# Two attention stages with routed experts: masks, maxima products and ring banks in another order on TensorE

### What is the reference?

```python
x = x + attn_a(layernorm(x))   # causal, ALiBi: softmax(q k^T/4 + alibi) v, 16 heads of 16
x = x + ffn(layernorm(x))      # 32 experts, top 6 of 4 groups, plus a shared expert
x = x + attn_b(layernorm(x))   # k and v through a latent of 64; scores times decay
x = x + ffn(layernorm(x))

# attn_b
scores = einsum('bhqd,bhkd->bhqk', qh, k_rec) / sqrt(d)
scores = scores * exp(-0.01 * abs(t[:, None] - t[None, :]))
out = einsum('bhqk,bhkd->bhqd', softmax(scores), v_rec)
return out @ W_o
```

### What does the change do?

In each duo the first pair of scores is made, then half of the duo's maxima products, then the second pair, then the other products but the last, then the weighing of the duo before, then the last product, and only then the stages. Each head's mask follows its own scores. At a round's edge, from the third round on, the ring carries for each of its banks the wait of its last user in the round before, in place of waits for all of them ahead of the round's first product. In attention a, the load of the batch after next stands ahead of the load of the sum and of the stores of the halves in SyncE's queue.

```diff
+    def carry(self, plan, freed):
+        for i, each in enumerate(freed):
+            self.held[(len(plan) - len(freed) + i) % len(self.banks)] = each
...
                 if not first:
                     load_stack(n, 3)
+                if more and owed is None:
+                    load_x(n + 2)
                 if not first:
                     load_sum(n - 1)
                 if not last:
                     store_halves(n + 1)
-                if more and owed is None:
-                    load_x(n + 2)
...
-            def scores(n, g, d):
+            def scores(n, g, d, pair):
...
-                if d == 0:
+                if d == 0 and pair == 0:
                     pe.wait_ge(m_in, 16 * NMI * (G * n + g + 1))
-                for pair in range(2):
-                    pe.wait_ge(p_ready, NP2 * n + UNITS * g + 2 * d + pair + 1)
-                    for hh in range(2):
-                        h = 2 * pair + hh
-                        nc.tensor.matmul(sbank[pair][:, hh, q0:q1], kst[g][:, h, kb * P:(kb + 1) * P],
-                                         qst[f][g][:, h, q0:q1], start=True, stop=False)
-                    for hh in range(2):
-                        mm = nc.tensor.matmul(sbank[pair][:, hh, kb * P:(kb + 1) * P], identb[:],
-                                              maskb[:, f, :], start=False, stop=True)
-                    mm.then_inc(s_mm, 1)
+                pe.wait_ge(p_ready, NP2 * n + UNITS * g + 2 * d + pair + 1)
+                for hh in range(2):
+                    h = 2 * pair + hh
+                    nc.tensor.matmul(sbank[pair][:, hh, q0:q1], kst[g][:, h, kb * P:(kb + 1) * P],
+                                     qst[f][g][:, h, q0:q1], start=True, stop=False)
+                    mm = nc.tensor.matmul(sbank[pair][:, hh, kb * P:(kb + 1) * P], identb[:],
+                                          maskb[:, f, :], start=False, stop=True)
+                mm.then_inc(s_mm, 1)
...
+            def left_by(key, n):
+                if key[0] == "p1":
+                    return p1_max, HG * TB * (G * n + key[1]) + key[2] + 1
+                return {"rrank": (rank_read, n), "rdown": (radded, 2 * n - 1 + key[1])}[key[0]]
...
-                        scores(n, g, d)
+                        scores(n, g, d, 0)
                         if g == d == 0:
-                            pe.wait_ge(p1_max, NP1 * n + HG * TB * 2)
-                            pe.wait_ge(on_ready, G * n - 1) if not first else pe.wait_ge(ml_ready, 1)
+                            if first or second:
+                                pe.wait_ge(p1_max, NP1 * n + HG * TB * 2)
+                                pe.wait_ge(on_ready, G * n - 1) if second else pe.wait_ge(ml_ready, 1)
+                            else:
+                                plan = plan_round(*KINDS[2])
+                                ring.carry(plan, [left_by(key, n - 1) for key in plan[-3:]])
                             if second:
                                 pe.wait_ge(r_in, 128)
                                 pe.wait_ge(before_cast, 1)
-                            elif not first:
-                                pe.wait_ge(radded, 2 * (n - 1))
-                        for r, i in tiles(g, d, last):
+                        some = tiles(g, d, last)
+                        half = len(some) // 2
+                        for r, i in some[:half]:
+                            pass1(ring, n, r, i)
+                        scores(n, g, d, 1)
+                        for r, i in some[half:-1]:
+                            pass1(ring, n, r, i)
+                        if d:
+                            weigh(n, g, d - 1)
+                        elif not (first and g == 0):
+                            weigh(n, g - 1, ND - 1)
+                        for r, i in some[half:][-1:]:
                             pass1(ring, n, r, i)
                         if moves_max(g, d, last):
                             transpose_max(ring, n, g + 1)
                         for name, r in stages(g, d, *kind):
                             stage(ring, n, name, r)
-                        if d:
-                            weigh(n, g, d - 1)
-                        elif not (first and g == 0):
-                            weigh(n, g - 1, ND - 1)
```

### Where does the old version spend its time?

How to read it: one execution, slowest core, us unless ns; L and a number is a source line. 1 busy time by engine, 2 the same in 40 slices (tenths; PEclk the granted TensorE clock), 3 DMA queues, 4 the chain that set the end, 5 groups by cost and what they waited for, 6 DMA issues and landing times. The chain is left out here.

```text
span 2913.0 us, 54407 instructions
## 1 busy us (share of the span) xinstructions
PE 2376.5 (82%) x15044; PEld 1618.5 (56%) x15045; DVE 1606.2 (55%) x5714; ACT 1202.2 (41%) x2439; POOL 926.0 (32%) x985
## 2 busy tenths in 40 slices
PE   4998888889874999954799988888899983999970
PEld 2555544545544999942445544444455542899970
DVE  4655554554643666653465655555465633566647
ACT  2333222223312666650354444343445531666650
POOL 0003213213334666631101404040412333566650
PEclk7998888888986999975899989998899996999995
DMA  6435335335367666658565656473745448766659
GB/s 156 106 101 147 98 100 150 95 98 150 100 227 238 189 190 189 189 180 183 123 132 122 180 111 176 96 190 84 202 111 138 117 151 273 225 190 191 189 173 368
DMA packets 294497, 467.99 MB, mean 161 GB/s; under 512 B 36169, under 2 KB 196057, under 8 KB 294313
## 3 DMA queue, kind: packets, MB, share of 16 engines
q1 hardware_dynamic: 218976, 310.22, 38.5%
q0 software_dynamic: 63120, 147.38, 17.6%
q10 hardware_dynamic: 12224, 8.39, 1.0%
HBM read 263.23 MB, written 202.72 MB: 160 GB/s over the span
## 5 line engine op out<-in xcount | busy, mean ns | idle before, releaser
L1591 POOL DMA_INDIRECT ys<-ey,eplace x448 | 431.6, 963 | 327.6 <-issue 188.6
L1034 ACT ACTIVATE pt_b<-s_b,sfac_b 128x512 f32<-128x512 f32 (+3 forms) x512 | 380.9, 792 | 338.2 <-PE s_b L767 322.3
L1186 DVE CUSTOM_DVE_ANT_0 r_b<-r_b,dwin_b 128x512 f32<-128x512 f32 x512 | 343.9, 715 | 270.1 <-PE r_b L744 255.2
L1622 PEld LDWEIGHTS ebg<-exT,ewup 128*128 128x128 f32 x3584 | 473.7, 193 | 31.4 <-DVE ewup L1693 7.2
L1622 PE MATMUL ebg<-exT,ewup 128*128 128x128 f32 x3584 | 478.3, 277 | 3.7 <-DVE ehT L1700 3.7
L1693 DVE COPY ewup<-w_exp 128x512 f32 x448 | 191.8, 429 | 326.3 <-PE ebg L1622 236.6
L1186 DVE CUSTOM_DVE_ANT_0 r_a<-r_a,cwin_a 128x128 f32<-128x128 f32 (+3 forms) x512 | 240.8, 514 | 153.9 <-PE r_a L744 129.7
L764 PE MATMUL s_b<-stacks 104*128 104x128 f32 (+3 forms) x1024 | 288.5, 376 | 31.3 <-ACT pt_b L1034 18.8
L1034 ACT ACTIVATE pt_a<-s_a 128x1024 f32<-128x1024 f32 (+3 forms) x256 | 169.6, 702 | 294.7 <-PE s_a L767 273.4
L1630 PE MATMUL eby<-w_exp,ehT 128*128 x896 | 268.2, 382 | 1.2 <-ACT ey L1667 1.2
L764 PEld LDWEIGHTS s_b<-stacks 104*128 104x128 f32 x1024 | 161.0, 198 | 182.4 <-issue 100.7
(11 more groups left out here) (304 smaller groups left out, 3448.7 us busy)
## 6 DMA issues: line engine op xcount, KB each, us to landing
stacks<-qk SPq DMA_DIRECT2D x320, 256.0 KB, 5.2
ext<-xs SPq DMA_DIRECT2D x448, 160.0 KB, 2.4
w_exp<-ys SPq DMA_DIRECT2D x8, 3072.0 KB
xl_b<-ys POOLq DMA_DIRECT2D x42, 512.0 KB
w_exp<-in_gu SPq DMA_DIRECT2D x4, 4096.0 KB, 26.5
qk<-hi_b SPq DMA_DIRECT2D x64, 256.0 KB
qk<-hi_a SPq DMA_DIRECT2D x48, 256.0 KB
qk<-lo_b SPq DMA_DIRECT2D x48, 256.0 KB
```

The source lines that it names most:

```text
L1034: nc.scalar.activation(pt[d % 2][pair][:, :, q0:q1], sbank[pair][:, :, q0:q1], ACT.Exp, scale=sfac[:, f, kb:kb + 1] if decayed else 1.0).t ...
L1186: nc.vector.tensor_tensor_reduce(out=bank[:, 0:cols], in0=bank[:, 0:cols], in1=other, scale=1.0, scalar=LOW, op0=ALU.mult if decayed else ...
L1591: nc.gpsimd.indirect_dma_start(ys_dram, bass.IndirectOffsetOnAxis(ap=at, axis=0), y[q % NB][:], None).then_inc(y_out[q % NB], 16)
L1622: mm = nc.tensor.matmul(bg[q % 2][:, half, :], wup[q % 2][:, (2 * c + half) * FI:(2 * c + half + 1) * FI], xT[q % 2][:, c, :], start=c == ...
```

### How fast was the old version?

| | |
|---|---|
| time before, median of 3 | 2917.76 us (2895.73 to 2919.8) |
| profiled execution | 2914.67 us, span 2913.0 us |
| TensorE busy (PE) | 2376.5 us, 82% |
| TensorE weight loads (PEld) | 1618.5 us, 56% |
| VectorE busy (DVE) | 1606.2 us, 55% |
| ScalarE busy (ACT) | 1202.2 us, 41% |
| GpSimd busy (POOL) | 926.0 us, 32% |
| mean granted TensorE clock | 0.884 |

### Did it help?

Slower: a run takes 1.4% more time than it did.

The changed kernel takes 2952.65 us (median of 4 runs, 2946.11 to 2965.8) against 2918.78 us (4 runs): a ratio of 1.0135, 95% interval 1.0069 to 1.0202. The medians differ by 34 us; by the ratio it is 39. Medians are over all executions, and ratios leave out those more than 1.5% above the fastest of the same kernel.

What follows compares the result with a forecast made beforehand. TensorE was taken to set the pace in both attention stages; 2918 us less 40 in the first and 10 in the second gave 2868, with a few us given back 2872 us, range 2835 to 2922.

Steps and rivals of the forecast that it cites:

- its busy time would stay as it is: TensorE in both attention stages: no product is added or dropped, so only its waits can shrink.
- The sum of the waits: Both attention stages: 2918 - 40 - 10 = 2868 us, a few us given back in later waits, 2872 us.
- 40 us off the first attention: First attention: about half of 34.9 us ring-bank waits and of 22.9 us value-projection waits go, over 1.4 windows.
- 10 us were to go: Second attention: 10 us fewer waits for copied output and exponentials, net of what waits for DMA-loaded stacks take back.
- a mask costs some 0.05 us: Mask order in the score pairs: scores do not visibly lean on one another, so counted as nothing.
- strongest way to slower: Score pairs: second score's weight load exposed behind a mask, 0.05 us at 768 pairs, 38 us, about 2950; slower 0.11.
- partly covered by work now placed between: Second attention: waits for copied output, 11.4 us, and exponentials, 11.3 us, partly covered; within the 10 us counted.
- as guessed: First attention's value projection: four waits, 22.9 us, stem from VectorE statistics awaiting a load now issued earlier; half counted.
- DMA waits would take back some: Second attention: 34.2 us of waits for DMA-loaded stacks are not shortened and may grow; netted in the 10 us.

### Why was the prediction wrong?

The prediction said 2872 us, faster: TensorE's waits would shrink by some 50 us and its busy time would stay as it is. Measured: 2952.65 us after 2918.78, slower by 1.35% by the ratio.

**The main cause** is two parts of the change that had been counted at nothing or as a gain: each mask directly behind its own score, and the weighing ahead of the duo's last maxima product and of the stages. The masks lengthen TensorE's work, the weighing's place makes it wait, and together they hold its clock at half for longer behind such waits: over both attention stages TensorE was busy for 351 us at half clock (a granted clock of 0.5, 1.2 GHz) against 267 before. Either part undone by itself makes the kernel faster than before: with the masks put back behind the pair it took 2896.44 us, 56 us less than as changed; with the weighing put back behind the stages 2870.21 us, 82 us less; with both put back 2858.08 us.

**The sum of the waits failed first.** The prediction took 40 us off the first attention: half of 57.8 us of waits for VectorE in 600 us, times 1.4 for the stage (it lasts 758 us, which is 1.26 times 600). These waits fell by more, to 21.1 us, but waits for stacks by DMA rose from 4.3 to 31.7 us, and all of the stage's waits were 93 us after 92. In the second attention 10 us were to go; there the waits rose from 115 to 134 us; those for stacks by DMA alone rose from 48 to 83 us over the stage (59 to 65 with either part or both put back).

**The masks between the scores.** The step that failed read: a mask costs some 0.05 us, "the scores do not visibly lean on one another, so I count nothing". They do. At full clock a score of 384 columns holds TensorE 0.18 us behind a maxima product and 0.26 us behind a 128-column mask. The load of its weights, 0.19 to 0.20 us in the trace, starts under the product just ahead: under a maxima product it is over before the score starts, under a mask of 0.04 us it is not. A duo of 384-column scores with interleaved masks is 0.14 to 0.15 us longer in each of three comparisons that change only this: 2.39 against 2.24 us, 2.44 against 2.29, 2.43 against 2.29; one of 128-column scores is only 0.03 to 0.05 us longer. Over both stages TensorE's busy time, with half of what ran at half clock taken off, is 37, 39 and 39 us longer in the same three comparisons, which is an estimate of the price. The prediction had this as its strongest way to slower, at 38 us, and the size was near; what it lacked was a reason to set it aside. That its time for this way, about 2950 us, was met so closely is in part luck, for it had neither the weighing nor the clock in it. What misled is that the rows it read show pairs behind a weighing and behind a mask, both dear, and none behind a long product to compare them with. In the kernel before, a pair of 384-column scores behind a mask takes 0.44 us to its own masks; behind a maxima product it takes 0.36.

The Trainium skill, page "TensorE: Matmul & The Clock Gate", section "The mechanism", says that a weight load aimed at a row group without conflict, or at the background weight buffer, is pulled ahead of the products in flight. The trace agrees, for one product only: the load starts under the product just ahead of its score, so it hides as far as that product lasts, 0.18 us behind a maxima product and 0.26 us behind a mask.

**The weighing ahead of the last maxima product and the stages.** The prediction said that the waits for the copied output, 11.4 us in 700, and for the exponentials, 11.3 us, would be "partly covered by work now placed between". Those for the exponentials halved, those for the copy grew, from 14.0 to 22.5 us over attention b. VectorE's queue was not changed: it copies the output only behind the reduction of the duo's last maxima product, which before came ahead of the weighing on TensorE. With the weighing ahead of it the copy still stands behind that reduction, and TensorE runs out of other work sooner. With the weighing moved back behind that one product the kernel took 2891.77 us and this wait was 6.9 us; with the weighing behind the stages it was 7.4 us. TensorE's work by itself gained from the earlier weighing: by the same estimate as above it is 23 to 25 us less than with the weighing behind the stages.

**The step that was missing: the clock.** The prediction counted waits at their length. In the changed kernel a wait of 2.41 us for the copy was followed by 17 us at a granted clock of 0.51, that is 1.2 GHz. Half of the additional 84 us that TensorE was busy at half clock, 42 us, is time that no list of waits shows. With 21 us of longer waits (227 against 206) and 9 us less work (the rest of the change and the weighing's place save more of it than the masks add) this gives 54 us; the two stages of the profiled execution grew by 51. The Trainium skill, same page, section "What's actually happening", says that the throttled state is the default and that activity releases it; the stretches here agree, at 0.50 to 0.51 behind a wait and 0.97 in the stretch after it.

**The two losses overlap.** With both parts undone the kernel took 94 us less than as changed, where 56 and 82 would make 138. What they share is the half clock. At one place of six rounds of attention b the changed kernel waits 1.7 to 2.4 us for the copied output, and 82 us at half clock follow in all. With the masks behind the pair the same waits are as long and 24 us follow; with the weighing moved back behind the last product or the stages the waits are at most 1.22 us and none follow. The mean granted clock of every execution bears it out: 0.868 to 0.871 as changed, 0.874 to 0.893 with either part or both undone, 0.875 to 0.889 before. With interleaved masks on the kernel before and nothing else it was 0.877 to 0.887, no lower, and the time 2940.06 us, 0.7% more than the kernel before. Why the clock stays low longer with interleaved masks was not settled. Beside the weighing behind the stages the masks cost only 12 us of medians, within the intervals: their 39 us of work are largely met by 22 us less of waits and 9 us less at half clock.

**What was right, and what was luck.** With masks and weighing as before, the products between the pairs, the singly awaited banks and the earlier load take the kernel to 2858.08 us, a ratio of 0.9787 (0.9751 to 0.9823), about the gain that the prediction counted for the whole change. But most of it did not come the way that was forecast: in the profiled executions TensorE's waits in both stages are 193 us after 206, and its busy time, which was to stay as it is, is 30 us shorter. In attention a the four waits of the value projection, 22.9 us, vanished with VectorE's four waits for the next batch's rows, 24.6 us, as guessed; the load was not tried by itself, but with the masks alone changed these waits stayed (22.0 us). That DMA waits would take back some was right in kind and too small. What each of the three remaining parts brings was not separated; with both pairs together and all else as changed the time was 2955.28 us, no clear difference from the changed kernel.

### What carries over to other kernels?

Look at what stands ahead of each product before reordering: here a short product hid little of the next one's weight load, so short ones belong together, behind long ones, and not one between each two long ones. When a product moves ahead in one queue, follow its result into the other engine's queue, which was not moved: there it may stand behind work that now comes later. And price a wait of a few microseconds by the granted clock behind it, not by its length alone.

### What did the runs show of the hardware that was not expected?

- A 128-column bf16 product leaves 0.08 us of the next 384-column product's time uncovered (0.26 against 0.18 us between starts), though a mask itself adds only 0.04 to 0.05 us.
- A weighing (f32, 32 columns of weights) starts 0.16 us behind a mask and 0.40 us behind a maxima product, where a score starts 0.04 and 0.31 us behind them: some 0.1 us is spent in either case on the step to the weighing, so moving it away from the mask saved nothing (a duo grew from 2.39 to 2.45 us). What the step is spent on was not tried.
- Waits of like length at the same place of a round were followed by very different times at half clock: five waits of 2.33 to 2.41 us by 17, 10, 17, 3 and 17 us with interleaved masks, five of 2.36 to 2.39 us by 7, 3, 7, 7 and 0 us with the masks behind the pair.
